# Router logits by four 32-column fp32 products in place of eight fp32r products, with two transposes moved forward

## What was changed

The router's stationary operand becomes the fp32 weights `full_rout` (128 x 32, zero beyond the 8 experts), its moving operand 128 tokens of an fp32 copy of the turned z3, `z3_full`, in the order that a blockwise 32 x 32 transpose needs. Four such products go to the four 32-column quarters of the array and to the four 32-partition blocks of PSUM. ScalarE writes `z3_full` in a new pass after `z3_hi`; the router waits for that pass, the experts for `z3_lo`, and `z3_lo` itself for both ScalarE passes. VectorE gets the logits token by token with one transpose in place of the sum of two parts. The turn of z3 moves from behind the first value tile to the front of the step, the turn of z2 from behind the second value tile to behind the first. The top-two selection drops a cast and merges two pairs of instructions into one each. Not shown: the dropped or new semaphores, the preparation of the weights, and the zero fill of `full_rout`.

```diff
@@ -126,7 +126,7 @@
         eps_rows = sb("eps_rows", [P, 4, TILES])
-        expert_ids = sb("expert_ids", [P, 2, E])
+        expert_ids = sb("expert_ids", [P, TILES * 2, E])
         g0_row = sb("g0_row", [P, C])
...
@@ -149,7 +148,7 @@
         full_exp = sb("full_exp", [P, E * C])
-        full_rout = sb("full_rout", [P, E])
+        full_rout = sb("full_rout", [P, BLOCK])
@@ -174,14 +173,14 @@
         z3 = sb("z3", [P, TILES, C])
+        z3_full = sb("z3_full", [P, TOKENS])
         z3_hi = sb("z3_hi", [P, TOKENS], F32R)
         z3_lo = sb("z3_lo", [P, TOKENS], F32R)
-        logits = sb("logits", [P, TILES, E])
+        logits = sb("logits", [P, TILES, BLOCK])
         top_logit = sb("top_logit", [P, TILES, 8])
         top_index = sb("top_index", [P, TILES, 8], U32)
-        top_id = sb("top_id", [P, TILES, 2])
-        logit_gap = sb("logit_gap", [P, TILES])
-        gap_tanh = sb("gap_tanh", [P, TILES])
+        logit_gap = sb("logit_gap", [P, TILES, 2])
+        gap_tanh = sb("gap_tanh", [P, TILES, 2])
         top_prob = sb("top_prob", [P, TILES, 2])
...
@@ -284,6 +283,10 @@
             return t.rearrange("p (j t a) -> p t j a", j=QUADS, t=TILES)
+
+        def tokens_of(t, j):
+
+            return t[:].rearrange("c (t j r) -> c j t r", t=TILES, j=QUADS)[:, j]
@@ -421,6 +424,12 @@
+                g = s - 4
+                if live(g):
+                    wait_for(pe, z3_ready, g)
+                    wait_for(pe, silu_ready, s - 2)
+                    turn(turn_b, lambda t: z3[:, t, :], z3_turned)
+
                 g = s - 3
@@ -435,12 +444,6 @@
-                    g = s - 4
-                    if t == Z3_TURN and live(g):
-                        wait_for(pe, z3_ready, g)
-                        wait_for(pe, silu_ready, s - 2)
-                        turn(turn_b, lambda t: z3[:, t, :], z3_turned)
-
                     g = s - 2
@@ -449,16 +452,14 @@
                 if live(g):
-                    wait_for(pe, z3_lo_ready, g)
+                    wait_for(pe, z3_full_ready, g)
                     if live(s - 5):
...
                         wait_for(pe, relu_ready, s - 3, HB)
-                    for t in range(TILES):
-
-                        tok, both_parts = slice(t * P, (t + 1) * P), hidden[1][:, t * 2 * E:(t + 1) * 2 * E]
-                        pe.matmul(both_parts, z3_hi[:, tok], rout_parts[:], start=True, stop=False)
-                        last = pe.matmul(both_parts[:, 0:E], z3_lo[:, tok], rout_parts[:, 0:E], start=False, stop=True)
+                    for j in range(QUADS):
+                        last = pe.matmul(hidden[1][j * BLOCK:(j + 1) * BLOCK, 0:P], full_rout[:], tokens_of(z3_full, j),
+                                         start=True, stop=True, tile_position=(0, j * BLOCK))
                     last.then_inc(router_done, 1)
@@ -518,6 +519,7 @@
                 if live(g):
+                    wait_for(pe, z3_lo_ready, g)
                     for c in range(CHUNKS):
@@ -562,6 +564,8 @@
                     act.activation(z3_hi[:], turn_b[:], ACT.Identity, bias=1.0).then_inc(z3_hi_ready, 1)
+                    wait_for(act, router_done, g - 1)
+                    act.activation(z3_full[:], turn_b[:], ACT.Identity, bias=1.0).then_inc(z3_full_ready, 1)
...
@@ -742,6 +743,7 @@
                     wait_for(dve, z3_hi_ready, s - 4)
+                    wait_for(dve, z3_full_ready, s - 4)
                     dve.scalar_tensor_tensor(z3_lo[:], turn_b[:], 1.0, z3_hi[:].bitcast(F32), ALU.add, ALU.subtract
@@ -760,9 +762,8 @@
                 if live(s - 4):
-                    parts = hidden[1][:, 0:TILES * 2 * E].rearrange("p (t h e) -> p t e h", t=TILES, h=2)
                     wait_for(dve, router_done, s - 4)
-                    dve.tensor_reduce(logits[:], parts, mybir.AxisListType.X, ALU.add).then_inc(logits_ready, 1)
+                    dve.transpose(logits[:].rearrange("p t e -> p (t e)"), hidden[1][:, 0:P]).then_inc(logits_ready, 1)
@@ -776,7 +777,7 @@
                     for t in range(TILES):
-                        last = dve.max(top_logit[:, t, :], logits[:, t, :])
+                        last = dve.max(top_logit[:, t, :], logits[:, t, 0:E])
                     last.then_inc(top_logit_ready, 1)
@@ -784,12 +785,12 @@
                     dve.wait_ge(top_logit_ready, count(s - 4))
-                    dve.tensor_tensor(logit_gap[:], top_logit[:, :, 1], top_logit[:, :, 0], ALU.subtract).then_inc(logit_gap_ready, 1)
+                    dve.tensor_tensor(logit_gap[:], top_logit[:, :, 0:2], top_logit[:, :, 1::-1], ALU.subtract).then_inc(logit_gap_ready, 1)
                 if live(s - 3):
...
                     for t in range(TILES):
-                        last = dve.max_index(top_index[:, t, :], top_logit[:, t, :], logits[:, t, :])
+                        last = dve.max_index(top_index[:, t, :], top_logit[:, t, :], logits[:, t, 0:E])
                     last.then_inc(top_index_ready, 1)
@@ -798,15 +799,10 @@
                     dve.wait_ge(top_index_ready, count(s - 4))
-                    dve.tensor_copy(top_id[:], top_index[:, :, 0:2]).then_inc(top_id_ready, 1)
+                    dve.tensor_tensor(one_hot[:].rearrange("p t j e -> p (t j) e"), expert_ids[:],
+                                      top_index[:, :, 0:2].unsqueeze(3).to_broadcast([P, TILES, 2, E]), ALU.is_equal).then_inc(one_hot_ready, 1)
                     wait_for(dve, gap_tanh_ready, s - 4)
-                    dve.tensor_scalar(top_prob[:, :, 0], gap_tanh[:], -0.5, 0.5, ALU.mult, ALU.add)
-                    dve.tensor_scalar(top_prob[:, :, 1], gap_tanh[:], 0.5, 0.5, ALU.mult, ALU.add).then_inc(top_prob_ready, 1)
-                    dve.wait_ge(top_id_ready, count(s - 4))
-                    for j in range(2):
-                        last = dve.tensor_tensor(one_hot[:, :, j, :], expert_ids[:, 0:1, :].to_broadcast([P, TILES, E]),
-                                                 top_id[:, :, j:j + 1].to_broadcast([P, TILES, E]), ALU.is_equal)
-                    last.then_inc(one_hot_ready, 1)
+                    dve.tensor_scalar(top_prob[:], gap_tanh[:], 0.5, 0.5, ALU.mult, ALU.add).then_inc(top_prob_ready, 1)
...
```

More of the change, by code:

```diff
@@ L49 @@
 X, T0, T1, X1 = range(4)
-Z3_TURN, Z2_TURN = 0, 1
+Z2_TURN = 0
 SCALAR_TILE = 1
@@ L139, in metaformer_layer @@
         exp_lo = sb("exp_lo", [P, E * C], F32R)
-        rout_parts = sb("rout_parts", [P, 2 * E], F32R)
         whiten = sb("whiten", [P, C])
@@ L214, in metaformer_layer @@
             sem(n) for n in ("x_tok_ready", "z1_ready", "silu_ready", "z2_ready", "z2_hi_ready"))
-        z2_full_ready = sem("z2_full_ready")
+        z2_full_ready, z3_full_ready = sem("z2_full_ready"), sem("z3_full_ready")
         relu_ready, squared_ready = sem("relu_ready"), sem("squared_ready")
@@ L227, in metaformer_layer @@
         logits_ready = sem("logits_ready")
-        top_logit_ready, top_index_ready, logit_gap_ready, top_id_ready, top_prob_ready, one_hot_ready, one_hot_weighted, gates_ready = (
-            sem(n) for n in ("top_logit_ready", "top_index_ready", "logit_gap_ready", "top_id_ready", "top_prob_ready",
+        top_logit_ready, top_index_ready, logit_gap_ready, top_prob_ready, one_hot_ready, one_hot_weighted, gates_ready = (
+            sem(n) for n in ("top_logit_ready", "top_index_ready", "logit_gap_ready", "top_prob_ready",
                              "one_hot_ready", "one_hot_weighted", "gates_ready"))
@@ L678, in prepare_mix @@
                     dve.tensor_tensor(full_exp[:, part], means[:], raw_exp[:, part], ALU.add)
-                dve.tensor_tensor(full_rout[:], rout_means, raw_rout[:], ALU.add).then_inc(full_ready, 1)
+                dve.tensor_tensor(full_rout[:, 0:E], rout_means, raw_rout[:], ALU.add).then_inc(full_ready, 1)
             def prepare_experts():
@@ L684, in prepare_experts @@
                 dve.wait_ge(weights_split, 1)
-                dve.tensor_copy(exp_hi[:], full_exp[:])
-                dve.tensor_copy(rout_parts[:, 0:E], full_rout[:]).then_inc(weights_hi_ready, 1)
+                dve.tensor_copy(exp_hi[:], full_exp[:]).then_inc(weights_hi_ready, 1)
                 dve.wait_ge(weights_hi_ready, 2)
-                dve.tensor_tensor(exp_lo[:], full_exp[:], exp_hi[:].bitcast(F32), ALU.subtract)
-                dve.tensor_tensor(rout_parts[:, E:], full_rout[:], rout_parts[:, 0:E].bitcast(F32), ALU.subtract
-                                  ).then_inc(weights_split, 1)
+                dve.tensor_tensor(exp_lo[:], full_exp[:], exp_hi[:].bitcast(F32), ALU.subtract).then_inc(weights_split, 1)
             def pair_statistics(src, row, pairs=range(TILES // 2)):
@@ L874, in _ @@
                 pool.memset(eps_rows[:, row, :], eps)
+            pool.memset(full_rout[:], 0.0)
             pool.memset(minus_half[:], -0.5).then_inc(constants_ready, 1)
```

## The program it belongs to

```python
def _L0_ffn_ref(x, router_w, router_b, expert_w, expert_b):
    router_probs = jax.nn.softmax(x @ router_w + router_b, axis=-1)
    top_p, top_i = jax.lax.top_k(router_probs, K)          # K = 2 of E = 8
    top_p = top_p / jnp.sum(top_p, axis=-1, keepdims=True)
    expert_out = jnp.einsum('bnd,edc->bnec', x, expert_w) + expert_b
    gathered = jnp.take_along_axis(expert_out, top_i[..., None], axis=2)
    return jnp.einsum('bnk,bnkc->bnc', top_p, gathered)
...
x = x + _L0_conv_ref(_ln_c(x), ...)     # norms, silu gate, 128->512->128 mix, sigmoid gate
t = _to_tokens(x)
t = t + _L0_ffn_ref(_ln_t(t), L0_ffn_router_w, L0_ffn_router_b, L0_ffn_expert_w, L0_ffn_expert_b)
x = _from_tokens(t, x)
```

## Where the time went without the edit

| | before |
|---|---|
| time, median of 3 runs (lowest, highest) | 2118.8 us (2116.75, 2119.61) |
| the profiled execution's own time | 2119.13 us |
| its span in the trace | 2117.3 us |
| granted TensorE clock, mean | 0.995 of full speed |
| PE busy (share of the span) | 2072.4 us (98%) |
| PE weight loads | 1853.0 us (88%) |
| DVE (VectorE) | 1933.7 us (91%) |
| ACT (ScalarE) | 1792.0 us (85%) |
| POOL (GpSimd) | 1117.1 us (53%) |
| chain that ended last: PE's share | 97% |

### Its profile

One profiled execution on the slowest core, in us unless ns is written; L12 is line 12 of the kernel. 1 busy time (PEld: TensorE's weight loads), 2 busy tenths in 40 slices (PEclk: granted clock), 3 DMA queues, 4 the chain that ended last, 5 costly groups with the idle time before them and its releaser, 6 DMA issues.

```text
span 2117.3 us, 49312 instructions
## 1 busy us (share of the span) xinstructions
PE 2072.4 (98%) x13404; PEld 1853.0 (88%) x13404; DVE 1933.7 (91%) x6548; ACT 1792.0 (85%) x4356; POOL 1117.1 (53%) x1553
## 2 busy tenths in 40 slices
PE   4999999999999999999999999999999999999998
PEld 2888888988988988988888898898898898889887
DVE  5899999999999999999999999999999999999975
ACT  3888888888888888888888888888888888888874
POOL 1355555555555555555555555555555555555542
PEclk8999999999999999999999999999999999999999
DMA  2488988998998998998899899899899899889977
GB/s 67 83 171 179 186 178 178 184 182 174 185 183 174 183 183 177 181 184 177 178 184 181 176 186 181 174 185 183 174 183 183 177 180 186 177 179 184 177 151 144
DMA packets 241031, 366.86 MB, mean 173 GB/s; under 512 B 27363, under 2 KB 159715, under 8 KB 224868
## 3 DMA queue, kind: packets, MB, share of 16 engines
q0 software_dynamic: 91008, 297.84, 73.3%
q1 hardware_dynamic: 149988, 68.63, 13.5%
HBM read 35.01 MB, written 33.55 MB: 32 GB/s over the span
## 4 chain that ended last, share of the span: by engine, by line
PE 97%; DVE 1%; ACT 1%; issue 1%; POOL 0%; DMA 0%; SPq 0%; POOLq 0%; DVEq 0%; ACTq 0%
PE psum L433 21%; PE psum L376 17%; PE psum L377 17%; PE psum L378 17%; PE psum L410 8%; PE psum L498 5%; PE psum L506 5%; PE psum L461 3%; PE psum L460 2%; POOL rstd L923 0%; PE psum L417 0%; ACT z L553 0%; DMA wout<-in_w_out_t 0%; DVE bn L695 0%; DVE weighted L836 0%
## 5 line engine op out<-in xcount | busy, mean ns | idle before, releaser
L433 PE MATMUL psum<-wvalue,squared 128*128 128x128 f32 x4096 | 520.9, 275 | 1.4 <-ACT squared L599 0.6
L836 DVE TENSOR_TENSOR weighted<-psum,gates 128x1024 f32<-128x1024 f32 x384 | 465.4, 1212 | 51.4 <-PE psum L378 36.0
L433 PEld LDWEIGHTS psum<-wvalue,squared 128*128 128x128 f32 x4096 | 498.1, 192 | 14.1 <-issue 2.4
L553 ACT ACTIVATE z<-t,shift,rstd 128x128 f32<-128x128 f32 x1024 | 424.1, 505 | 10.7 <-POOL shift L926 10.7
L376 PE MATMUL psum<-exp_hi,z_hi 128*128 128x512 f32 x1024 | 417.0, 407 | 1.0 <-DVE weighted L836 1.0
L882 POOL DMA_DIRECT2D weighted<-weighted x378 | 407.3, 1077 | 5.1 <-issue 5.1
L377 PE MATMUL psum<-exp_lo,z_hi 128*128 128x512 f32 x1024 | 406.3, 397 | 0.0
L378 PE MATMUL psum<-exp_hi,z_lo 128*128 128x512 f32 x1024 | 405.7, 396 | 0.0
L923 POOL TENSOR_TENSOR rstd<-var_eps,minus_half 128x12 f32<-128x12 f32 (+1 forms) x129 | 290.2, 2250 | 216.9 <-DVE var_eps L705 216.9
L594 ACT ACTIVATE relu<-psum 128x512 f32<-128x512 f32 x512 | 304.8, 596 | 16.1 <-PE psum L378 2.8
L599 ACT ACTIVATE squared<-relu 128x512 f32<-128x512 f32 x512 | 308.3, 631 | 0.0
(11 more groups left out here) (99 smaller groups left out, 4014.0 us busy)
## 6 DMA issues: line engine op xcount, KB each, us to landing
weighted<-weighted POOLq DMA_DIRECT2D x126, 1024.0 KB, 8.7
weighted<-weighted POOLq DMA_DIRECT2D x126, 512.0 KB, 6.1
x_in<-in_x SPq DMA_DIRECT2D x512, 64.0 KB, 3.1
t<-x_tok POOLq DMA_DIRECT2D x128, 256.0 KB, 5.8
out<-y_out SPq DMA_DIRECT2D x512, 64.0 KB, 1.6
weighted<-weighted POOLq DMA_DIRECT2D x126, 256.0 KB, 6.6
weighted<-x POOLq DMA_DIRECT2D x126, 256.0 KB, 3.7
raw_exp<-in_expert_w SPq DMA_DIRECT2D x1, 512.0 KB
```

The lines of the kernel that those rows point to most:

```text
L433: last = pe.matmul(value[:, t * C:(t + 1) * C], squared[:, j, t * P:(t + 1) * P], wvalue[:, j, :], start=(j == 0), stop=(j == HB - 1))
L553: last = act.activation(dst[:, t, :], src[:, t, :], ACT.Identity, bias=shift[:, row, t:t + 1], scale=rstd[:, row, t:t + 1])
L836: dve.tensor_tensor(weighted[:, q, :, t * C:(t + 1) * C], expert_pairs[t % PAIRS].rearrange("p (e c) -> p e c", e=E), gates[:, t, :].unsqu ...
```

## Expected

The prediction took TensorE to set the pace: 2119 us, less 64 us for the overlapping router products, plus 10 us given back, is 2065 us. Range 2045 to 2119 us in 8 cases of 10.

## Timing with the edit

Faster: a run takes 2.5% less time than it did.

| | before | after |
|---|---|---|
| time, median of 4 runs (lowest, highest) | 2118.89 us (2116.75, 2119.61) | 2065.28 us (2062.41, 2065.82) |
| ratio, 95% interval | | 0.9746 (0.9729 to 0.9763) |
| span in the trace | 2117.3 us | 2062.9 us |
| PE busy | 2072.4 us (98%) | 2016.7 us (98%) |
| DVE busy | 1933.7 us (91%) | 1905.3 us (92%) |

A forecast was written before the change was run, and what follows sets the result against it.

The forecast's parts named there:

- The quarters overlap, 0.4 us together, 0.5 us saved a step.: Router stage: four fp32 products largely overlap, 0.4 us together, saving about 0.5 us in each of 128 steps, 64 us.
- ScalarE's new pass fits in front of the old one, as z3's turn comes earlier.: ScalarE before the z3_hi pass: the added 0.60 us pass starts in 0.53 us of idle time, let in by z3's earlier turn.
- z2's turn has 0.2 us left.: TensorE at z2's turn: moved forward to about 1009.14 us, it still starts 0.2 us after ScalarE finishes z2.
- 10 us given back, by z2's turn and busier DMA.: Whole kernel: 10 us of the saving taken back for the tight z2 turn and for busier DMA.
- VectorE sheds four or so small instructions.: VectorE: about four small instructions fewer, and it still waits 0.54 us for TensorE later; no separate saving given.

## Review

### Why the prediction was right

The main cause, shown by two runs: TensorE ran back to back and set the step, and four fp32 products on 32 columns each, put in four different quarters of the array, run at the same time. The router stage fell from 0.91 to 0.35 us, and the step from 15.98 to 15.53 us; from 200 to 1900 us no wait of TensorE shows in either trace. With the same four products all in one quarter the stage took 0.99 us and the kernel 2143.4 us, slower than the kernel before (2118.5 us, the median of 13 runs beside it). With the set of four issued twice, the second set cost 0.23 us, as much as one product.

- *The quarters overlap, 0.4 us together, 0.5 us saved a step.* Right in kind; the stage measured 0.35 us. But 0.17 us of its saving of 0.56 us goes into a later entry to the stage, and the step gained 0.46 us, 59.0 us from the first to the last router, where 64 us was forecast. The Trainium skill, page "TensorE: Matmul & The Clock Gate", section "Measured speedup vs the span model", gives a pack the length of one product and about 4 ns for each further tile. The run with the set issued twice agrees for its second set, 0.23 us, if the length of a product is taken as the 0.22 us from one to the next. The first set takes 0.12 us more, for which that section has no term.
- *ScalarE's new pass fits in front of the old one, as z3's turn comes earlier.* Right that it fits. But the pass did not need the earlier turn, and the earlier turns were worth more than they were given: with both in their old places the kernel took 2083.9 us, 18.6 us more. There ScalarE finishes the new pass and idles for z2's turn; with the router shorter, the chain from z2's turn over ScalarE's passes for z2 and z1 comes in last, and z1's turn starts 0.51 us behind the router's start in place of 0.35.
- *z2's turn has 0.2 us left.* Right: in the step read, ScalarE finishes z2 at 1017.60 us (1015.92 + 1.68) and the turn begins at 1017.81 us. TensorE's recorded waits for ScalarE before a turn are five in each kernel, 27.5 us before and 29.9 us after, nearly all in the fill.
- *10 us given back, by z2's turn and busier DMA.* This is the step that failed, though the sum did not show it. Neither cost anything that can be read: z2's turn did not wait in the loop, and the largest transfers land after 8.8 us where it was 8.7. What was given back in the trace is 4.5 us in the fill, which the prediction did not look at: z2's and z3's earlier turns hold up value products that are ready, TensorE stands for 2.62 us ahead of z3's, and then the granted clock is 0.57 on the mean of 8 us. Not all of that belongs to the order: with the router's set issued twice, the same wait left the clock at 1.00, and the first router came 1.6 us later than before. That 2065 us met 2065.3 us so closely is luck: the gain in the steps was put 5 us too high and the loss 5 us too high.
- *VectorE sheds four or so small instructions.* It sheds three in each step (6162 instructions in all for 6548), and they are of no account: with the turns forward and the shorter selection but the old router, the kernel took 2121.5 us, 3 us more than before.

### What to carry to other kernels

Products with few output columns can run side by side: if the tokens can be split, put the parts in different column quarters, with the narrow operand stationary (here 0.35 us in four quarters against 0.99 us in one), and count the pack as one product plus what entering and leaving costs (here 0.22 + 0.12 us, and a start 0.17 us later). When a stage of the pacing engine gets shorter, look for the chain through another engine that then comes in last: here it began at z2's turn, and 18.6 of the 53.6 us hung on turning z3 and z2 earlier. And read the fill apart from the steps: an order that is right in the loop can make the first group wait.

### What the runs showed of the hardware

- Weight loads for different column quarters, over the same 128 rows, overlap: eight of 108 ns lie within 0.16 us. In one quarter they hardly do: eight of 110 ns span 0.79 us.

```profile
1010.87 0.79 PEld L461 LDWEIGHTS psum<-z_full,full_rout 128*32 128x32 f32 x8
```

- The Trainium skill, page "TensorE: Matmul & The Clock Gate", section "The mechanism", says in its list that a weight load overlaps with products in flight only when the row group differs; a sentence above it also allows a load into a background weight buffer. Here all loads use the same rows and differ in the column quarter alone. Still they lie between 1005.49 and 1005.65 us, when the first products (from 1005.50) are in flight, and the stage of four products of 0.22 us takes 0.35 us; the measurement decides.
- The loads for the next full-width transposes come after a pause of 0.20 us behind the 32-column products, in four quarters and in one alike. Why was not tried.
- A wait of 2.60 to 2.62 us of TensorE in the fill was followed by the 1.2 GHz level in one trace (granted clock 0.57 from 66 to 74 us) and by an unchanged 1.00 in the same window of three others, with the set issued twice, with all products in one quarter, and with the old router.
